# Three of four lines of a row group transposed on TensorE instead of one, and four slots for the outgoing row sums

### What is the reference?

```python
q = einsum('oc,bchw->bohw', Wq, x) + bq      # 64 channels
k = einsum('oc,bchw->bohw', Wk, x) + bk      # 64 channels
v = einsum('oc,bchw->bohw', Wv, x) + bv      # 512 channels
energy_H = where(diag, -inf, einsum('bchw,bciw->bhwi', q, k))
energy_W = einsum('bchw,bchj->bhwj', q, k)
attn = softmax(concatenate([energy_H, energy_W], -1), -1)
out = einsum('bciw,bhwi->bchw', v, attn[..., :h]) + einsum('bchj,bhwj->bchw', v, attn[..., h:])
return gamma * out + x
```

### What was edited?

`LOADED` falls from 3 to 1: of each group one line is loaded through `x_lines` (256 KB) and three are transposed on TensorE, each into the PSUM bank of `ps_t` whose number is the parity of a running count of turned lines. Bank 0 is copied out by ScalarE, bank 1 by VectorE; a transpose waits until the copy of the line before last, from its own bank, is done. The ring for turned lines has 3 groups (`T_RING`), and `ost`, of which the rows stage used half of each of two slots, is cut into four slots for outgoing row sums.

```diff
-LOADED = 3
+LOADED = 1
+TURNED = LINES - LOADED
-T_RING = 4
+T_RING = 3
+O_RING = 4
+    def turned(self, r):
+        return self.n * TURNED + r - LOADED
...
-        x_third = sb("x_third", [P, T_RING, C])
+        x_turned = sb("x_turned", [P, T_RING, TURNED * C])
+        sums_stored = [sem(f"sums_stored{i}") for i in range(O_RING)]
+        turned_ok = [sem(f"turned_ok{i}") for i in range(2)]
...
+        def sums_out(g, pair):
+            first = (g.n % O_RING * PAIRS + pair) * C
+            return ost[:, :, :].rearrange("p s n -> p (s n)")[:, first:first + C]
...
-            def keep_third(g):
-                act.wait_ge(xt_mm, g.n + 1)
+            def keep_turned(g, r):
+                act.wait_ge(xt_mm, g.turned(r) + 1)
                 wait(act, z_mm, (g.n - T_RING + 1) * LINES)
-                nc.scalar.activation(x_row(g, LOADED), ps_t[g.s][:, :], ACT.Copy).then_inc(third_ok, 1)
+                nc.scalar.activation(x_row(g, r), ps_t[0][:, :], ACT.Copy).then_inc(turned_ok[0], 1)
...
-                    wait(dve, stored[g.s], g.n // 2 * 32)
+                    wait(dve, sums_stored[g.n % O_RING], g.n // O_RING * 32)
                 dve.wait_ge(z_mm, g.line(2 * pair + 2))
-                nc.vector.tensor_copy(ost[:, g.s, pair * C:(pair + 1) * C], ps_z[pair][:, :]).then_inc(zw_ok, 1)
+                nc.vector.tensor_copy(sums_out(g, pair), ps_z[pair][:, :]).then_inc(zw_ok, 1)
+            def keep_turned(g, r):
+                dve.wait_ge(xt_mm, g.turned(r) + 1)
+                wait(dve, z_mm, (g.n - T_RING + 1) * LINES)
+                nc.vector.tensor_copy(x_row(g, r), ps_t[1][:, :]).then_inc(turned_ok[1], 1)
...
             def transpose_x(g, r):
-                wait(pe, third_ok, g.n - 1)
+                wait(pe, turned_ok[g.turned(r) % 2], g.turned(r) // 2)
                 for ck in range(CK):
-                    last = nc.tensor.transpose(ps_t[g.s][:, ck * P:(ck + 1) * P],
+                    last = nc.tensor.transpose(ps_t[g.turned(r) % 2][:, ck * P:(ck + 1) * P],
...
                 if project:
                     project_other(project)
-                    transpose_x(project, LOADED)
+                    for r in range(LOADED, LINES):
+                        transpose_x(project, r)
```

More of the change, by code:

```diff
@@ L198, in criss_cross @@
         xt_mm = sem("xt_mm")
-        third_ok = sem("third_ok")
+        turned_ok = [sem(f"turned_ok{i}") for i in range(2)]
         z_mm = sem("z_mm")
@@ L221, in x_row @@
         def x_row(g, r):
-            if r == LOADED:
-                return x_third[:, g.n % T_RING, :]
+            if r >= LOADED:
+                return x_turned[:, g.n % T_RING, (r - LOADED) * C:(r - LOADED + 1) * C]
             return x_lines_in[:, g.n % L_RING, r * C:(r + 1) * C]
@@ L243, in tile_done @@
             def tile_done(g):
-                sp.wait_ge(xt_mm, g.n + 1)
+                sp.wait_ge(xt_mm, (g.n + 1) * TURNED)
             def load_x(g):
@@ L276, in load_early_sums @@
                 tile_done(last_in_slot(sums_slot(c)))
-                for slot in range(2):
-                    sp.wait_ge(stored[slot], (NR - LATE) // 2 * 32)
+                for slot in range(O_RING):
+                    sp.wait_ge(sums_stored[slot], (NR - LATE - slot + O_RING - 1) // O_RING * 32)
                 for second in range(2):
@@ L286, in store_sums @@
                 sp.wait_ge(zw_ok, (g.n + 1) * PAIRS)
+                sums = ost[:, :, :].rearrange("p s (o a c) -> p (s o) a c", o=O_RING // 2, c=C)
                 for second in range(2):
@@ L290, in store_sums @@
                                  .rearrange("a (w c) -> w a c", c=C),
-                                 ost[second * WH:(second + 1) * WH, g.s, 0:PAIRS * C]
-                                 .rearrange("w (a c) -> w a c", c=C)).then_inc(stored[g.s], 16)
+                                 sums[second * WH:(second + 1) * WH, g.n % O_RING]
+                                 ).then_inc(sums_stored[g.n % O_RING], 16)
             def store_output(c, first, past, landed):
@@ L305, in late_sums @@
                         sp.dma_start(tiles[line:line + 1, sums_slot(c0), :],
-                                     ost[second * WH:second * WH + LINES, g.s,
-                                         pair * C:(pair + 1) * C]).then_inc(last_in, 16)
+                                     sums_out(g, pair)[second * WH:second * WH + LINES]).then_inc(last_in, 16)
             c0 = group(NR)
@@ L342, in _ @@
             tile_done(last_in_slot(sums_slot(group(NR + 1))))
-            for s in range(2):
-                sp.wait_ge(stored[s], NR // 2 * 32)
+            for slot in range(O_RING):
+                sp.wait_ge(sums_stored[slot], NR // O_RING * 32)
             load_sums(group(NR + 1))
@@ L358, in _ @@
             for s in range(2):
-                sp.wait_ge(stored[s], NR // 2 * 32 + NC // 2 * 16)
+                sp.wait_ge(stored[s], NC // 2 * 16)
             sp.wait_ge(tail_stored, 16)
@@ L481, in _ @@
             for g in range(-3, NR):
-                keep, weigh, third = row(g + 2), group(g + 1), row(g + 3)
+                keep, weigh, turn = row(g + 2), group(g + 1), row(g + 3)
                 if keep:
@@ L490, in _ @@
                     pt_high(weigh)
-                if third:
-                    keep_third(third)
+                for r in range(LOADED, LINES):
+                    if turn and turn.turned(r) % 2 == 0:
+                        keep_turned(turn, r)
                 if WV_SPLIT <= g < WV_SPLIT + 2:
@@ L635, in output @@
                 if r == 0:
-                    dve.wait_ge(stored[c.s], NR // 2 * 32 + c.n // 2 * 16)
+                    if c.n < 2:
+                        for slot in range(c.s * O_RING // 2, (c.s + 1) * O_RING // 2):
+                            dve.wait_ge(sums_stored[slot], NR // O_RING * 32)
+                    wait(dve, stored[c.s], c.n // 2 * 16)
                     dve.wait_ge(small, c.n * SMALL + SMALL)
@@ L646, in _ @@
             for g in range(-3, NR):
-                now, keep, weigh = row(g), row(g + 2), group(g + 1)
+                now, keep, weigh, turn = row(g), row(g + 2), group(g + 1), row(g + 3)
                 if g == NR - 1:
@@ L670, in _ @@
                     keep_own(keep)
+                for r in range(LOADED, LINES):
+                    if turn and turn.turned(r) % 2 == 1:
+                        keep_turned(turn, r)
                 if g == WV_SPLIT:
@@ L789, in row_sums @@
                         wait(pe, zw_ok, (g.n - 1) * PAIRS + pair + 1)
-                    if r == LOADED:
-                        pe.wait_ge(third_ok, g.n + 1)
+                    if r >= LOADED:
+                        pe.wait_ge(turned_ok[g.turned(r) % 2], g.turned(r) // 2 + 1)
                     nc.tensor.matmul(ps_z[pair][second * WH:(second + 1) * WH, :],
@@ L823, in transpose_stats @@
                 pe.wait_ge(exp_ok, NR)
-                pe.wait_ge(third_ok, NR)
+                pe.wait_ge(turned_ok[0], (NR * TURNED + 1) // 2)
                 nc.tensor.transpose(ps_t[0][0:H // 2, 0:P], row_top[:, :], ident[:, :])
```

### What does the profiler show before the change?

How to read it: one execution, slowest core, us unless ns; L and a number is a source line. 1 busy time by engine, 2 the same in 40 slices (tenths; PEclk the granted TensorE clock), 3 DMA queues, 4 the chain that set the end, 5 groups by cost and what they waited for, 6 DMA issues and landing times.

```text
span 549.4 us, 9902 instructions; the slowest of 8 cores (544.4 to 549.4 us)
## 1 busy us (share of the span) xinstructions
PE 495.3 (90%) x2882; PEld 361.3 (66%) x2882; DVE 307.0 (56%) x629; ACT 190.4 (35%) x549; POOL 168.7 (31%) x140
## 2 busy tenths in 40 slices
PE   3997888889889887875899999999999999999996
PEld 2763555545546555532588888888888888888885
DVE  0534344444444443356666676777767666686763
ACT  0532323333323333323244433444234442344410
POOL 1000000000000000005266557555575556665470
PEclk9997999999989999977599999999999999999999
DMA  7999999999999999996627555775567655676312
GB/s 213 321 343 312 317 329 314 319 318 323 314 318 329 320 309 325 267 323 198 194 88 199 159 170 166 229 190 158 172 172 231 179 160 175 177 231 169 139 76 78
DMA packets 26697, 128.05 MB, mean 233 GB/s; under 512 B 3198, under 2 KB 3198, under 8 KB 16542
## 3 DMA queue, kind: packets, MB, share of 16 engines
q1 hardware_dynamic: 26646, 127.42, 75.5%
HBM read 93.78 MB, written 33.55 MB: 232 GB/s over the span
## 4 chain that ended last, share of the span: by engine, by line
PE 62%; DMA 29%; DVE 4%; issue 2%; SPq 1%; ACT 1%; DVEq 0%; ACTq 0%
DMA row_sums<-ost 28%; PE ps_y L844 11%; PE ps_y L846 11%; PE ps_y L845 11%; PE ps_t L834 5%; PE ps_y L732 4%; PE ps_e L758 3%; PE ps_z L792 3%; PE ps_z L819 3%; PE ps_z L817 3%; PE ps_z L818 3%; DVE ost L610 2%; PE ps_p L778 2%; PE ps_y L739 2%; DMA tiles<-x_rows 1%
## 5 line engine op out<-in xcount | busy, mean ns | idle before, releaser
L377 POOL TENSOR_TENSOR x_lo<-tiles,x_hi 128x512 fp32r<-128x512 f32 x64 | 82.6, 1292 | 117.4 <-ACT x_hi L462 117.4
L610 DVE COPY ost<-ps_z 128x512 f32<-128x512 f32 x64 | 41.5, 686 | 121.1 <-DMA row_sums<-ost 120.1
L844 PE MATMUL ps_y<-wv_hi,t_hi 128*128 128x512 f32 x256 | 105.9, 414 | 0.7 <-DVE t_lo L615 0.7
L792 PE MATMUL ps_z<-x_lines_in,pt_row 128*64 128x512 f32 x192 | 71.0, 689 | 34.4 <-DVE ost L610 34.3
L846 PE MATMUL ps_y<-wv_hi,t_lo 128*128 128x512 f32 x256 | 100.5, 393 | 0.0
L845 PE MATMUL ps_y<-wv_lo,t_hi 128*128 128x512 f32 x256 | 99.8, 390 | 0.0
L469 ACT ACTIVATE t_hi<-ps_t 128x512 fp32r<-128x512 f32 x64 | 38.1, 595 | 154.1 <-PE ps_t L834 154.0
L383 POOL TENSOR_TENSOR xb<-tiles,gbv 128x512 f32<-128x512 f32 x64 | 82.4, 1290 | 1.2 <-DVE ost L642 1.2
L389 POOL TENSOR_TENSOR wv_lo<-xb,wv_hi 128x512 fp32r<-128x512 f32 x4 | 5.2, 1312 | 245.2 <-ACT wv_hi L479 245.2
L732 PEld LDWEIGHTS ps_y<-tiles,wqk 128*128 128x128 f32 x256 | 48.2, 199 | 41.6 <-issue 36.1
L732 PE MATMUL ps_y<-tiles,wqk 128*128 128x256 f32 x256 | 67.0, 407 | 8.9 <-DMA tiles<-x_rows 8.9
(11 more groups left out here) (58 smaller groups left out, 634.1 us busy)
## 6 DMA issues: line engine op xcount, KB each, us to landing
tiles<-x_rows SPq DMA_DIRECT2D x31, 1024.0 KB, 15.7
x_lines_in<-x_lines SPq DMA_DIRECT2D x32, 768.0 KB, 17.6
row_sums<-ost SPq DMA_DIRECT2D x64, 256.0 KB, 11.3
tiles<-x_cols SPq DMA_DIRECT2D x16, 1024.0 KB, 9.4
tiles<-row_sums SPq DMA_DIRECT2D x15, 1024.0 KB, 8.4
out<-ost SPq DMA_DIRECT2D x15, 1024.0 KB, 6.3
tiles<-x_rows SPq DMA_DIRECT2D x4, 256.0 KB, 7.6
xb<-w_v SPq DMA_DIRECT2D x1, 1024.0 KB, 13.6
```

What stands on the lines that cost most here:

```text
L377: nc.gpsimd.tensor_tensor(x_lo[:, r, :], x_col(c, r), f32(x_hi[:, r, :]), ALU.subtract).then_inc(xcl_ok, 1)
L610: nc.vector.tensor_copy(ost[:, g.s, pair * C:(pair + 1) * C], ps_z[pair][:, :]).then_inc(zw_ok, 1)
L792: nc.tensor.matmul(ps_z[pair][second * WH:(second + 1) * WH, :], pt_row[:, g.s, r * WH:(r + 1) * WH], x_row(g, r), start=True, stop=True). ...
L844: nc.tensor.matmul(bank, t_hi[:, r, l], wv_hi[:, ck, :], start=ck == 0, stop=False)
```

### How long did it take before?

| what | value |
|---|---|
| median of 3 runs | 546.9 us |
| profiled execution: its own time; span of its slowest core | 550.97 us; 549.4 us |
| TensorE busy / VectorE / ScalarE / GpSimd | 495.3 / 307.0 / 190.4 / 168.7 us |
| first row-sum product (`ps_z<-x_lines_in,pt_row`) starts | 22.6 us |
| mean of one copy `x_third<-ps_t` (ScalarE); `ost<-ps_z` (VectorE), both 128x512 | 0.597 us; 0.685 us |

### What did the forecast say?

TensorE was to take over from DMA as the bound of the rows stage. Later first row sums, 29 iterations of 7.85 us and a shorter stage end moved the end about 4 us later: 550.5 us, range 540 to 556 us.

### What happened to the run time?

Run time went up by 1.4%.

| | before | changed |
|---|---|---|
| median, beside each other | 546.7 us | 554.5 us |
| ratio, 95% interval | | 1.0138 (1.0118 to 1.0158) |
| profiled execution: own time; span of its slowest core | 550.97; 549.4 us | 554.23; 552.7 us |
| mean granted TensorE clock, all cores | 0.958 to 0.972 | 0.994 |
| DMA bytes of that core | 128.05 MB | 111.32 MB |

The profiled execution of the kernel before, 550.97 us, isn't among the four runs behind its median here (546.29 to 547.66 us); that of the changed kernel, 554.23 us, is.

The account below looks back on a forecast made before the run.

Parts of the forecast that it names:

- DMA was the bound before, and the four slots don't lift it: Rows stage: DMA sets the pace before; the change leaves it about 5.7 us per group, four slots end store waits.
- VectorE's 78.0 us of waiting for stores: Rows stage before the change: VectorE waits in 19 groups, one every 7.37 us, for row-sum stores, and holds back TensorE.
- TensorE without waits: Rows stage iteration: 6.33 us on TensorE plus 1.16 us for two more transposed lines, 7.49 us.
- The wait for the bank: Third line of a group waits for the first line's bank, free after 1.6 us against 1.16 us: about 0.4 us.
- The strongest rival: Rows stage: bubble hidden or small, iteration near 7.45 us, time about 538 us; chance of faster by over 0.2%: 0.28.
- Filling: Start of the rows stage: three iterations of filling shift the first row sums from 22.6 to about 27.3 us.
- The way from group 29 to the columns stage: End of the rows stage: 23.1 us before, estimated at 17 us without store waits and a half clock.
- the shift: Start of the columns stage moves from 268.1 to near 272 us, and the end by as much: about 4 us later.

### Why the prediction had the direction right and the size low

The forecast was 550.5 us, slower by under 1%; measured were 554.5 us beside 546.7, slower by 1.4%.

**The main cause.** With three lines of four transposed, TensorE, with its wait for a PSUM bank, sets the pace of the rows stage, at 7.79 us for a group of lines, where the kernel before took 7.67 us on average in its profiled execution, held by DMA. Those 7.79 us are about 6.20 us that TensorE needed with one transposed line and no wait, 1.04 us for the two added lines, and 0.55 us of standing idle for a PSUM bank. The wait alone decides the sign: with the energies moved in front of the third line, and nothing else changed, the kernel took 539.5 us, 15 us less than the changed kernel and 2.4% less than the kernel before beside it. Of the 7.8 us between the two medians the traces show only 3.3: the first row sums come 6.2 us later, 29 iterations take 3.8 us more, and the end of the rows stage takes 6.9 us less. The other 4.5 us are nearly all the distance from the runs of the kernel before (546.7 us) to its traced execution (550.97 us).

**DMA was the bound before, and the four slots don't lift it: right.** The prediction read this from VectorE's 78.0 us of waiting for stores. With three lines loaded and four slots, the kernel took 550.4 us beside 552.8: TensorE waited for loads of the lines in place of stores. With three lines transposed and only two slots it took 554.6 us, the time with four. So the slots are worth at most 0.4% in the first and nothing that shows in the second. DMA ran at 320 GB/s before and at 233 after, from 60 to 180 us. The Trainium skill, "HBM Reference", section "Specifications (TRN2)", has about 358 GB/s for each core when both cores of a pair stream; this case stays below that with all 8 at work: 320 GB/s over those 120 us, and 343 GB/s in the highest of the 40 slices.

**TensorE without waits: 7.49 us predicted, 7.24 measured.** The prediction added 1.16 us for two more lines to a base of 6.33 us. That base was read from an iteration that still had a matmul at the lower clock in it. Between the starts of two row sums with no idle time between them, the kernel before shows 6.20 us (28.79 less 22.59):

```profile
22.59 1.50 PE L792 MATMUL ps_z<-x_lines_in,pt_row 128*64 128x512 f32 x5 
...
28.79 1.50 PE L792 MATMUL ps_z<-x_lines_in,pt_row 128*64 128x512 f32 x5 
```

The two added lines cost 1.04 us instead of 1.16: a line that follows another goes for 0.43 us (two take 1.02 us where one takes 0.59), and the third, alone, 0.55 to 0.60 us.

**The wait for the bank: 0.4 us predicted, 0.46 and 0.58 us measured.** Its mechanism was right, the copy of the first line out of bank 0 or 1 holding up the third. The wait was put too low because the third line could start 1.02 us after the first and not 1.16 us; that the bank comes free after 1.6 us was right (1.55 and 1.67). By luck the two misses cancel: the working gave 7.9 us for an iteration, the sum used 7.85, and it took 7.79. The strongest rival, an iteration of 7.45 us because the copies are ready in time, and 538 us, fell on this wait. Where the wait was taken away, by the energies in front of the third line, an iteration took 7.24 us and the kernel 539.5. The Trainium skill, "Perfetto Trace Analysis", section "Matmuls", has the rule that independent matmul groups should rotate through different PSUM banks, so that copies out of one overlap the matmuls of the next. Here two banks do rotate, and the trace shows where that isn't enough: three lines in a row, each 0.43 to 0.60 us, against a copy of 0.60 or 0.69 us and its signals.

**The ends of the stage: near.** Filling was to put the first row sums at 27.3 us, and they came at 28.8. In the first group the third line waited 1.69 us instead of 0.4, and the sixteen narrow projection matmuls ahead of it took 1.98 us where they took 1.10 before. The way from group 29 to the columns stage was to shrink from 23.1 to 17 us and took 16.2. So the columns stage was forecast to start at 272 us and started at 271.2.

**The step that failed: what the shift was added to.** The working gave a shift of about 4 us (3.1 measured), of which the forecast added 3.6 us to the median of 546.9 us. But the starts that it shifted were read from an execution of 550.97 us. The time of the changed kernel doesn't follow that of the kernel before, so the shift belonged on the traced execution: 550.97 + 3.6 = 554.6 us, against 554.5 measured. The prediction also took the kernel before for a fixed mark. Beside later runs it took 552.8 and 553.8 us, while the changed kernel took 554.6 (with two slots) and 555.1 us. The loss is 1.4% in one comparison and 0.2% in the other of the same two kernels. That DMA ran slower in the later comparisons is the likely reason, since only the DMA-bound kernel moved; it isn't shown, as no trace of the kernel before was taken in any of them. One trace points that way: the kernel with three lines loaded and four slots, run beside 552.8 us, moved 316 to 320 GB/s on its cores from 60 to 180 us, where the kernel before moved 319 to 324 in its execution of 550.97 us. The kernel before also has TensorE at half its clock in places, and how much of that there was at 546.7 us isn't known.

**The balance that the change passed over.** With two lines loaded and two transposed the kernel took 526.7 us, 4.7% less than the kernel before beside it. From 60 to 180 us an iteration took 6.64 us, and TensorE was 99% busy with DMA at 318 GB/s; later waits for loads made the average 6.85 us. The third transposed line, with its bank wait, adds 1.15 us to such an iteration and relieves a DMA that is then at 233 GB/s.

### What carries over to other kernels?

When work is moved from a full engine to another, put both sides in us per iteration for each amount that can be moved, and stop where they meet. Here, DMA by the KB of a group at 320 GB/s and TensorE without waits, that is 7.4 and 6.2 us at one transposed line, 6.6 and 6.6 at two, 5.7 and 7.2 at three. Count the buffers of a burst against the copy that frees them: here a burst of three through two banks stalled 0.55 us each time, and moving an independent piece in front of the third gave 15 us. Add a shift that is read from a trace to that trace's own execution, and time a DMA-bound kernel beside each variant.

### What did the runs show of the hardware?

- The time of the DMA-bound kernel before went from 546.7 to 553.8 us between comparisons; the TensorE-bound changed kernel took 554.5 and 555.1 us in the same two.
- A second fp32 128x512 line transposed right behind the first occupied TensorE for 0.43 us (four 128x128 transposes), against 0.59 us for a line that comes alone.
- From 60 to 180 us the granted clock was 1.00, the level of 2.4 GHz, though TensorE paused by 0.46 or 0.58 us in every iteration. In the kernel before it fell to half in some stretches in which TensorE had stood idle behind a store: after 1.42 us at 121.6 and 4.23 us at 236.5 a row-sum matmul took 1.06 us instead of 0.59. After 2.30 us at 211.9 it stayed at 0.59 us.
